# Row 4 flipped in a spare work buffer, half of the first tile weighted early, row sums carried by transfers, and the output bias added on VectorE

## What was changed

Row 4 is loaded into the work buffer that was free between the layers, and VectorE flips it in blocks of 32 by 32; the other rows are flipped in a new order with tile 15 to tile 12 last. The logits, the sigmoid and the weighting of the first half of the first tile are made before the last group of the batch before is finished. The row sums go from `agg` to `half_sums` by 32 transfers of 128 values per batch instead of by products. The output bias is added on VectorE rather than folded into `x1m` on GpSimd, and of the second layer's groups only the first is finished inside the wide loop. The queue no longer waits for the stores at the end of a batch.

```diff
-    T_LOADS = T // SLOTS
-    K_LOADS = (T - SLOTS) // SLOTS
-    LOADS = T_LOADS + K_LOADS
+    EXTRA = SLOTS
+    T_ORDER = [I for I in range(T - SLOTS) if I != EXTRA] + [*range(T - 1, T - SLOTS - 1, -1)]
+    NT = len(T_ORDER)
+    Q = 32
+    WORK_OF = (3, 1, 2, 0)
     LEFT = [0] * 5 + [G] * 7 + [2 * G] * 4
-    FLIPS = [(I, LEFT[I] + h * (T - LEFT[I]) // 2, LEFT[I] + (h + 1) * (T - LEFT[I]) // 2)
-             for I in range(T) for h in range(2)]
+    FLIPS = [(LEFT[I] + h * (T - LEFT[I]) // 2, LEFT[I] + (h + 1) * (T - LEFT[I]) // 2)
+             for I in T_ORDER for h in range(2)]
...
-    LATE_AT = [2, 3, 3] + [1] * 7 + [0] * (T - 10)
+    LATE_AT = [(0, 0), (2, 3), (1, 2)] + [(1, 0)] * 7 + [(0, 0)] * (T - 10)
...
-    OUT_AFTER, SUM_AFTER, VAR_AFTER, NORM_AFTER = (18, 20), (21, 25), (22, 26), (24, 28)
+    OUT_AFTER, SUM_AFTER, VAR_AFTER, NORM_AFTER = (18, 20), 21, 22, 25
     L3_POST_AFTER = [(2, 4), (2, 12), (3, 8)]
-    FLIP_AFTER = [(2, 0), (2, 2), (2, 4), (2, 6), (2, 10), (2, 14), (3, 0), (3, 2), (3, 6), (3, 8), (3, 10), (3, 14)]
+    FLIP_AFTER = [(2, 0), (2, 2), (2, 6), (2, 10), (2, 14), (3, 0), (3, 2), (3, 6), (3, 8), (3, 10), (3, 14)]
...
+        def K_slot(J):
+            return (T + 2 - J) % SLOTS
+        def T_slot(I):
+            if I >= T - SLOTS:
+                return K_slot(I)
+            return I if I < EXTRA else (I - 1) % SLOTS
+        T_uses = [[I for I in T_ORDER if T_slot(I) == s] for s in range(SLOTS)]
...
+            def load_extra(b):
+                if b:
+                    sp.wait_ge(k_used, (b - 1) * T + T - WORKS + 1)
+                sp.dma_start(work[:, WORK_OF[0], :], rows_of(b, EXTRA)).then_inc(extra_loaded, DMA)
...
             def batch(b, last):
                 for J in range(T - SLOTS - 1, -1, -1):
-                    load_K(b, J, rows_of(b, J))
+                    load_K(b, J)
+                if not last:
+                    load_extra(b + 1)
+                for g in range(NG):
+                    sp.wait_ge(agg_ready, b * AGG_ALL + (AGG_L1 + g + 1))
+                    for half in range(2):
+                        at = (half + 1) * C - 1
+                        for c in range(G):
+                            t = g * G + c
+                            sp.dma_start(half_sums[:, half, t:t + 1], agg[at:at + 1, g % 2, c * P:(c + 1) * P],
+                                         allow_slow_non_contiguous=True).then_inc(sums_turned[g % 2], DMA)
                 if not last:
...
+            def logits(b, i, h):
+                J = T - 1 - i
+                if i == 0 and h == 1:
+                    pe.wait_ge(adjT_ready, (b + 1) * 2 * NT)
+                elif h == 1 or i >= 2:
+                    pe.wait_ge(k_ready, b * 2 * T + (2 * (i - 1) + h + 1))
+                bank = 4 + 2 * h if i or h else 1
+                for q in range(2):
+                    at = (2 * h + q) * GN
+                    last = pe.matmul(ps[:, bank + q, :], ustat[:, J * P:(J + 1) * P], umov[:, at:at + GN],
+                                     start=True, stop=True)
+                last.then_inc(logits_done, 1)
...
-                    for c in range(G):
-                        at = (g % 2) * G + c
-                        last = pe.matmul(ps[:, g // 2 * 2, at:at + 1], agg[:, g % 2, c * P:(c + 1) * P], sel[:, :],
-                                         start=True, stop=True)
-                    last.then_inc(rowsum_done, 1)
...
-                pe.wait_ge(rowsum_read, b * 2 + 1)
...
+                        if (g, k) == L3_POST_AFTER[2] and not is_last:
+                            logits(b + 1, 0, 0)
+                for n in range(len(FLIP_AFTER), NT):
                     if not is_last:
-                        flip_row(b + 1, I)
-                    if I == len(FLIP_AFTER):
+                        flip_row(b + 1, n)
+                    if n == len(FLIP_AFTER):
                         post_L3(NG - 1)
...
-                act.wait_ge(rowsum_done, b * NG + 1)
+                act.wait_ge(sums_turned[0], DMA * 4 * G * b + DMA * 2 * G)
...
+            def add_columns(i, lo, hi):
+                J = T - 1 - i
+                return dve.tensor_add(work[:, WORK_OF[i % WORKS], lo:hi], rows[:, K_slot(J), lo:hi], adjT[:, J, lo:hi])
+            def flip_extra(b, groups):
+                dve.wait_ge(extra_loaded, DMA * (b + 1))
+                for a in groups:
+                    for q in range(P // Q):
+                        last = dve.transpose(adjT[q * Q:(q + 1) * Q, :, EXTRA * P + a * Q:EXTRA * P + (a + 1) * Q],
+                                             work[a * Q:(a + 1) * Q, WORK_OF[0], :]
+                                             .rearrange("p (j c) -> p j c", c=P)[:, :, q * Q:(q + 1) * Q])
+                if P // Q - 1 in groups:
+                    last.then_inc(extra_flipped, 1)
+            def weigh(b, i, h):
+                dve.wait_ge(sigmoid_done, b * 2 * T + (2 * i + h + 1))
+                J = T - 1 - i
+                bank = 4 + 2 * h if i or h else 1
+                part = work[:, WORK_OF[i % WORKS], h * HALF:(h + 1) * HALF]
+                dve.scalar_tensor_tensor(part, ps[:, bank:bank + 2, :].rearrange("p a n -> p (a n)"), 0.5, part,
+                                         ALU.mult, ALU.mult, accum_out=kpart[:, J, h:h + 1]).then_inc(k_ready, 1)
+            def begin_first_tile(b):
+                dve.wait_ge(extra_flipped, b + 1)
+                dve.wait_ge(row_loaded[K_slot(T - 1)], K_loaded(b, T - 1))
+                dve.wait_ge(adjT_ready, b * 2 * NT + 2 * (NT - SLOTS))
+                add_columns(0, POOL_COLS, (T - SLOTS) * P)
+                dve.wait_ge(pool_added, b * T + 1)
+                weigh(b, 0, 0)
...
-                    cut = POOL_COLS
-                    if i == 0:
-                        dve.wait_ge(adjT_ready, b * 2 * T + EARLY * 2)
-                        dve.tensor_add(work[:, 0, cut:EARLY * P], rows[:, J % SLOTS, cut:EARLY * P],
-                                       adjT[:, J, cut:EARLY * P])
-                        cut = EARLY * P
-                        dve.wait_ge(adjT_ready, b * 2 * T + 2 * T)
-                    dve.tensor_add(work[:, i % WORKS, cut:N], rows[:, J % SLOTS, cut:N],
-                                   adjT[:, J, cut:N]).then_inc(dve_added, 1)
-                add_row(0)
+                    add_columns(i, POOL_COLS, N).then_inc(dve_added, 1)
+                dve.wait_ge(adjT_ready, (b + 1) * 2 * NT)
+                add_columns(0, (T - SLOTS) * P, N).then_inc(dve_added, 1)
                 restart()
+                add_row(1)
                 for i in range(T):
                     J = T - 1 - i
-                    dve.wait_ge(pool_added, b * T + (i + 1))
                     dve.wait_ge(dve_added, b * T + (i + 1))
-                    for h in range(2):
-                        dve.wait_ge(sigmoid_done, b * 2 * T + (2 * i + h + 1))
-                        part = work[:, i % WORKS, h * HALF:(h + 1) * HALF]
-                        dve.scalar_tensor_tensor(part, ps[:, 4 + 2 * h:6 + 2 * h, :].rearrange("p a n -> p (a n)"),
-                                                 0.5, part, ALU.mult, ALU.mult,
-                                                 accum_out=kpart[:, J, h:h + 1]).then_inc(k_ready, 1)
+                    if i:
+                        dve.wait_ge(pool_added, b * T + (i + 1))
+                        weigh(b, i, 0)
+                    weigh(b, i, 1)
                     dve.wait_ge(k_ready, b * 2 * T + (2 * i + 2))
                     dve.tensor_scalar(deg[:, J:J + 1], kpart[:, J, 0:1], kpart[:, J, 1:2], DEG_EPS,
                                       ALU.add, ALU.max).then_inc(deg_ready, 1)
-                    if i + 1 < T:
+                    if i >= 1 and i + 1 < T:
...
+                    if layer == 0 and g >= 2:
+                        dve.wait_ge(sums_turned[g % 2], DMA * 4 * G * (b + 1))
...
-                    dve.wait_ge(rowsum_read, (b + 1) * 2)
+                    for half in range(2):
+                        dve.wait_ge(sums_turned[half], DMA * 4 * G * (b + 1))
+                    link(dve.scalar_tensor_tensor(rowsum[:, :], half_sums[:, 0, :], 1.0, half_sums[:, 1, :],
+                                                  ALU.add, ALU.add))
...
-                        if layer == 1 and n in SUM_AFTER:
-                            sum_L1(b, SUM_AFTER.index(n), result, seen, grp)
-                        if layer == 1 and n in VAR_AFTER:
-                            variance(yv_L1[VAR_AFTER.index(n)])
-                        if layer == 1 and n in NORM_AFTER:
-                            normalise(b, X_L1, NORM_AFTER.index(n), xa, yv_L1)
-                post_L1(b, 2, result, seen, grp)
-                post_L1(b, 3, result, seen, grp)
+                        if layer == 1 and n == SUM_AFTER:
+                            sum_L1(b, 0, result, seen)
+                        if layer == 1 and n == VAR_AFTER:
```

(123 more changed lines are left out.)

107 lines of the change are left out of this document (48 added, 59 removed).

## The computation

```python
def _L0_gnn_ref(x, W, U, w_scale):
    Ws = 0.5 * (W + jnp.swapaxes(W, -1, -2))
    A = jax.nn.sigmoid(U @ U.T)
    K = Ws * A[None, :, :]
    deg = jnp.maximum(K.sum(axis=-1), EPS)
    d = jax.lax.rsqrt(deg)
    K = K * d[:, :, None] * d[:, None, :]
    return w_scale * jnp.einsum('bnm,bmc->bnc', K, x)

def _L1_gnn_ref(latent_features, adjacency_matrix, node_mask, W0, b0, W1, b1, W2, b2, Wout, bout):
    def _gcn_layer(h, adj, W, b):
        return jax.nn.relu(jnp.einsum('bij,bjd->bid', adj, h @ W + b))
    h = _gcn_layer(latent_features, adjacency_matrix, W0, b0)
    h = _gcn_layer(h, adjacency_matrix, W1, b1)
    h = _gcn_layer(h, adjacency_matrix, W2, b2)
    return (h @ Wout + bout) * node_mask

def _L2_gnn_ref(X, A, W_neighbors, W_self, bias):
    deg = jnp.sum(A, axis=1)[..., None]
    inv_deg = jnp.where(deg != 0, 1.0 / deg, 0.0)
    message = jnp.einsum('bij,bjc->bic', A, X) * inv_deg
    return message @ W_neighbors + X @ W_self + bias

def _L3_gnn_ref(node_features, adjacency_matrix, kernel):
    adj = adjacency_matrix + jnp.eye(n, dtype=adjacency_matrix.dtype)
    row_sum = jnp.sum(adj, axis=-1)
    d_inv_sqrt = jnp.where(row_sum > 0, row_sum ** (-0.5), 0.0)
    norm_adj = d_inv_sqrt[:, :, None] * adj * d_inv_sqrt[:, None, :]
    return jax.nn.relu(jnp.einsum('bnm,bmu->bnu', norm_adj, node_features @ kernel))

x = _layernorm(x + _L0_gnn_ref(x, adj, U, w_scale))
x = _layernorm(x + _L1_gnn_ref(x, adj, nodemask[..., None], ...))
x = _layernorm(x + _L2_gnn_ref(x, adj, W_neighbors, W_self, bias))
x = _layernorm(x + _L3_gnn_ref(x, adj, kernel))
```

## The kernel as it stood

| | |
|---|---|
| time, median of 3 | 2463.45 us (2463.17 to 2465.03) |
| the profiled execution, by the same clock | 2464.15 us, span in the trace 2461.9 us |
| TensorE busy (matmul) | 2302.7 us, 94% of the span |
| VectorE busy | 1763.3 us, 72% |
| ScalarE busy | 1400.8 us, 57% |
| GpSimd busy | 846.1 us, 34% |
| granted TensorE clock, mean | 0.99 |

### One profiled run, no edit

One profiled execution on the slowest core, in us unless ns is written; L12 is line 12 of the kernel. 1 busy time (PEld: TensorE's weight loads), 2 busy tenths in 40 slices (PEclk: granted clock), 3 DMA queues, 4 the chain that ended last, 5 costly groups with the idle time before them and its releaser, 6 DMA issues. The chain is left out here.

```text
span 2461.9 us, 31940 instructions
## 1 busy us (share of the span) xinstructions
PE 2302.7 (94%) x11576; PEld 1319.6 (54%) x11616; DVE 1763.3 (72%) x3726; ACT 1400.8 (57%) x1730; POOL 846.1 (34%) x665
## 2 busy tenths in 40 slices
PE   6899998999989998899998999889998899988998
PEld 5258452674526745267452774427744277542763
DVE  2989448894588935889369883688836988378884
ACT  6677166671666716666167662666526675266750
POOL 1802327023370234602346023550235503264042
PEclk9999999999999999999999999999999999999999
DMA  8500274002740027300372003720127101371000
GB/s 285 186 1 1 78 235 155 1 1 78 252 137 1 1 95 252 120 1 1 110 253 103 1 14 111 257 86 1 41 96 262 69 1 52 97 267 52 1 1 9
DMA packets 70334, 231.43 MB, mean 94 GB/s; under 512 B 40614, under 2 KB 41508, under 8 KB 48676
## 3 DMA queue, kind: packets, MB, share of 16 engines
q1 hardware_dynamic: 70180, 229.40, 27.4%
HBM read 225.18 MB, written 4.19 MB: 93 GB/s over the span
## 5 line engine op out<-in xcount | busy, mean ns | idle before, releaser
L993 DVE TENSOR_TENSOR adj_lo<-adjT,adj_hi 128x1024 fp32r<-128x1024 f32 x512 | 638.8, 1281 | 67.1 <-PE ps L430 42.3
L735 ACT ACTIVATE adj_hi<-adjT 128x1024 fp32r<-128x1024 f32 x512 | 540.9, 1060 | 200.0 <-PE ps L430 198.2
L428 PE MATMUL ps<-adj_hi,msg_hi 128*128 128x512 f32 x1024 | 412.5, 403 | 11.6 <-DVE adj_lo L993 9.4
L1107 POOL TENSOR_TENSOR rstd<-var,neghalf 128x4 f32<-128x4 f32 (+1 forms) x136 | 146.9, 1080 | 747.9 <-DVE var L853 660.3
L430 PE MATMUL ps<-adj_hi,msg_lo 128*128 128x512 f32 x1024 | 400.1, 391 | 0.0
L429 PE MATMUL ps<-adj_lo,msg_hi 128*128 128x512 f32 x1024 | 399.3, 390 | 0.0
L690 ACT ACTIVATE ps<-ps 128x1024 f32<-128x1024 f32 x256 | 259.3, 1016 | 145.3 <-PE ps L468 145.3
L1124 POOL TENSOR_TENSOR work<-rows,adjT 128x1024 f32<-128x1024 f32 x128 | 302.4, 2363 | 64.1 <-DMA rows<-in_adj 48.1
L895 DVE SCALAR_TENSOR_TENSOR work<-ps,work 128x1024 f32<-128x1024 f32 x256 | 304.0, 1223 | 15.5 <-ACT ps L690 2.2
L709 ACT ACTIVATE work<-ps 128x512 f32<-128x512 f32 x96 | 57.2, 595 | 431.3 <-PE ps L416 368.5
L1166 POOL TENSOR_TENSOR xb<-boutb,mask 128x256 f32<-128x256 f32 x32 | 50.5, 1578 | 724.3 <-DVE msg_lo L998 724.3
(11 more groups left out here) (99 smaller groups left out, 2578.2 us busy)
## 6 DMA issues: line engine op xcount, KB each, us to landing
rows<-in_adj SPq DMA_DIRECT2D x168, 1024.0 KB, 4.9
rows<-in_adj SPq DMA_DIRECT2D x56, 768.0 KB, 4.2
xa<-in_x SPq DMA_DIRECT2D x32, 128.0 KB, 2.5
out_x<-xb SPq DMA_DIRECT2D x32, 128.0 KB, 5.4
adjT<-in_L_gnn_U SPq DMA_DIRECT2D x1, 128.0 KB, 2.8
w<-in_L_gnn_W SPq DMA_DIRECT2D x2, 64.0 KB
b1b<-in_L_gnn_b SPq DMA_DIRECT2D x1, 64.0 KB
b2b<-in_L_gnn_b SPq DMA_DIRECT2D x1, 64.0 KB
```

The source lines that it names most:

```text
L428: pe.matmul(ps[:, g, :], msg_hi[:, k, :], adj_hi[:, h, o, :], start=(k == 0), stop=False)
L735: act.activation(adj_hi[:, n % HI_SLOTS, :, :], piece(n), ACT.Copy).then_inc(hi_ready, 1)
L993: dve.tensor_sub(adj_lo[:, n % LO_SLOTS, :, :], piece(n), adj_hi[:, n % HI_SLOTS, :, :].bitcast(fp32)).then_inc(lo_ready, 1)
```

## Timing with the edit

Run time went down by 3.0%.

The changed kernel takes 2389.8 us (2386.9 to 2393.6), against 2464.1 us before: a ratio of 0.970, with a 95% interval of 0.968 to 0.972. That is faster, as forecast, but by 74 us where 46 us were forecast, and 8 us under the low end of the range (2398 us).

The account below looks back on a forecast made before the run. TensorE was taken to bound first-layer products through the wide product, VectorE the opening row-tile loop. Row sums, batch boundary and added cost gave 2463 - 26 - 24 + 4 = 2417 us, range 2398 to 2445 us.

Parts of the forecast that it names:

- Row sums: On TensorE, four small products per batch, about 0.81 us each, go: 3.2 us per batch, 26 us in eight.
- The feared loss: Slow four-byte transfers hold back ScalarE's third group; TensorE stands some 10 us per batch, about 2495 us; slower given 0.08.
- The wide product: TensorE sets the pace to its end; normalising behind it and the bias on VectorE cost 0.5 us per batch, 4 us.
- The border of the batches: Between batches, VectorE's 5.2 us falls to about 3.1 us; with flips ending earlier, 3 us off per batch, 24 us.
- VectorE's block flips: At the batch boundary, taken as some 9 us without a pricing row, going into VectorE's idle gaps.

## Looking back

### Why the prediction had the direction right and the size wrong

The forecast was 2417 us, 46 us faster; the kernel takes 2389.8 us, 74 us faster. The main cause of the difference is the wide product, the stretch in which TensorE multiplies by `adjT` piece by piece while ScalarE and VectorE split each piece into a high and a low part. It went from 99.43 to 95.12 us per batch, and 3.4 us of that, 28 us in eight batches, had no term in the forecast.

Split by stretch, the 74.2 us of the two traces are: 27.6 us from the row sums, 24.2 us net from VectorE's and GpSimd's load in the wide product (27.7 us) and behind it (-3.5 us), 18.4 us from the way between batches, and 4 us from a granted clock that fell in fewer batches. The terms that the forecast did have came to 27.6 + 18.4 - 3.5 = 42.5 us where it had 46 us, so its direction was no luck.

**Row sums: right.** The prediction took 0.81 us of a TensorE without gaps for each of the four groups of small products per batch that turned the row sums, 26 us in all. At the full clock the stretch ahead of the wide product went from 36.16 to 33.59 us, and 0.88 us came off the wide product: 3.45 us per batch, 27.6 us. With the row sums alone put back on TensorE the kernel took 2416.1 us, with 96.0 us in the wide product and 36.16 us ahead of it. The feared loss did not come: the transfers of four-byte values landed in 2.1 us, and ScalarE waited for them 0.2 us in the whole run.

**The wide product: the step that failed.** The prediction had TensorE set the pace up to the end of the wide product. So it booked the bias moved to VectorE, and the second layer's second group finished behind the wide product instead of inside it, only as a cost of 0.5 us per batch, 4 us in all, and put their leaving the wide product at nothing. The cost was sized well, 0.4 us per batch. But TensorE waited for VectorE in the wide product. A piece takes TensorE 1.36 us, and VectorE starts a split every 1.14 us at best (a split lasts 1.22 us and overlaps the next), so VectorE has some 0.2 us to spare per piece, and whatever else it does there soon holds TensorE up. Two loads went away:

- GpSimd's eight small bias operations per batch ran beside eight of VectorE's splits, which took 1.63 to 1.76 us instead of 1.22 us. With the bias alone put back on GpSimd the wide product was 96.6 us, 1.5 us longer, and the kernel took 2404.4 us.
- The second group's sum, variance and normalisation took VectorE 3.0 us between splits, and TensorE lost 2.0 us over five pieces. With this group alone put back into the wide product, where with the bias on VectorE it takes 3.5 us, the wide product was 97.5 us, 2.4 us longer, and the kernel took 2412.4 us.

The signs stood in the trace of before: TensorE's waits for `adj_lo`, 9.4 us in the whole run, the mean split of 1281 ns beside 1224 ns for the median one, and 1.4 us of idle TensorE per batch inside a stretch that the prediction took for unbroken. The idle time alone would have told too little: with the bias put back on GpSimd, TensorE lost 1.5 us per batch while its idle time rose by 0.16 us. The Trainium skill (SBUF — State Buffer, SBUF: two separate sides) says that VectorE, in an operation with two inputs in SBUF, and GpSimd, in one that reads SBUF, take turns on a pair of ports that only one of them can hold. The trace agrees in that each slowed the other: the split from 1.22 to about 1.7 us, and GpSimd's operations to 1.6 us, where one of the same shape took 0.73 us without a VectorE split beside it. That the ports are the reason is the Trainium skill's account; the runs here show the slowing.

**The border of the batches: right mechanism, somewhat too large.** The prediction took 3 us per batch off the way from one batch into the next, 24 us in all. The border itself gave 3.2 us: the last layer's product with its flips 1.27 us less, and from there to the second tile 1.9 us less; VectorE's part from the last normalisation to the second tile went from 5.2 to 3.1 us, exactly as forecast. There are seven borders and one start (2.9 us). What was missed is that VectorE now waits at the loop's second and third tile for ScalarE, which makes the sigmoids and copies the late flips: 0.35 and 0.55 us, so that the loop is 0.9 us longer in a batch at the full clock, 6.4 us in all with the clock's falls in either kernel. That leaves 18.4 us. With only this part of the change left in, the kernel took 2440.8 us against 2463.0 us, a ratio of 0.991 (0.989 to 0.992). Its own moves (row 4 flipped on VectorE, the first half tile early, the stores not waited for) were not taken apart. VectorE's block flips took 11.4 us per batch where some 9 us were assumed; they lie in VectorE's gaps.

**The clock: not foreseen, and small.** In seven of eight batches before and three of eight after, the granted clock fell to 1.2 GHz at the beginning of the product ahead of the wide one, behind a gap of some 2.4 us on TensorE. This is worth 4 us of the 74: 24.5 us came off that stretch, and 20.6 us of it also at the full clock. Why it falls in some batches and not in others of the same kernel stays open.

### What to carry to other kernels

Price a move of work at both ends: at the place that it goes to, and in the stretch that it leaves. Where two engines run in step with little to spare (here 1.14 us against 1.36 us per piece), most of what is put on the nearly full one holds the other up (here 2.0 of 3.0 us), and a third engine can put it there as well by slowing it. Look in the trace for operations of one shape with two durations, and at what runs beside the long ones.

### What the runs showed of the hardware that was not expected

- VectorE's four normalising operations of 128 x 64 took 3.0 us instead of 0.98 us when GpSimd's 128 x 1024 addition (2.36 us) ran beside them, in both kernels; besides one scalar pair per partition they read one tensor, not two.
- A block flip on VectorE from 32 partitions of 512 fp32 values took 0.70 us, with 0.69 and 0.71 us as the extremes of 128.
- Batches of the same work differed with the clock. With the bias put back on GpSimd, the loop over the row tiles took 57.3 us in the one batch without a fall in it and 59.9 to 60.3 us in the five with the longest falls; in the changed kernel the stretch from the first product to the wide one took 33.6 us at the full clock and 35.1 to 36.6 us with a fall. Part-by-part differences of a few microseconds were only readable in batches at the full clock.
